# First output group of a three-layer macaron kernel taken by all eight token tiles at once, nine weight slabs resident, x loaded by one queue

### What is the reference?

```python
x = x + 0.5 * ffn(layernorm(x), qweight, scales, scaled_zeros, bias)   # w = q*scale + zero
x = x + attn(layernorm(x), mask, weight, bias)                         # w = weight * block_on
x = x + 0.5 * ffn(layernorm(x), qweight, scales, scaled_zeros, bias)
```

### What was edited?

The first layer takes groups 0 to 6 with all eight tiles, so two passes' worth of slabs (32) are not loaded and prepared a second time. In the first pass nine slabs stay resident: the ring's eight buffers and U[1], which holds the scales of odd groups later. As each token tile comes in, its four transposes are followed by its matmuls with the slabs that are ready (4 for tile 0, then 6, 8 and 9; earlier tiles catch up). After tile 7 the remaining seven slabs run as an ordinary pass.

VectorE normalises half of each of these tiles (ScalarE did all), ScalarE does all the copies of the transposes to xnT (VectorE did half), and GpSimd prepares three of the nine slabs. The tiles of x are loaded by SP alone, where SP and ScalarE each loaded half. GpSimd adds the bias for the first pass right after its three slabs.

```diff
-PASSES = ([(0, 0, A), (0, 1, A), (0, 0, B), (0, 1, B)] + [(0, og, ALL) for og in range(2, 7)]
-          + [(0, 7, A), (0, 7, B)]
+PASSES = ([(0, og, ALL) for og in range(7)] + [(0, 7, A), (0, 7, B)]
...
+HEAD = 9
+SLOT = [s if s < HEAD else s - HEAD if s < 16 else s % RING for s in range(NS)]
...
+POOL_PREP = (3, 5, 7)
+READY = (4, 6, 8, 9, 9, 9, 9, 9)
...
+    buf = ring + [U[1]]
...
         for t in range(8):
-            for c in (0, 2):
+            for c in range(4):
                 s.dma_start(out=res(t, 1024 * c, 1024),
                             in_=x_in[128 * t:128 * (t + 1), 1024 * c:1024 * (c + 1)]
                             ).then_inc(sX[t][c], 16)
...
-        for t in range(8):
-            for c in (1, 3):
-                a.dma_start(out=res(t, 1024 * c, 1024),
-                            in_=x_in[128 * t:128 * (t + 1), 1024 * c:1024 * (c + 1)]
-                            ).then_inc(sX[t][c], 16)
+        a.wait_ge(vEps, 1)
+        a.activation(junk[:], epsc[:], AF.Sqrt)
...
-        normalise(0)
-        normalise(1)
+        for t in range(8):
+            ln, n = t // 4, 4 * (t % 4)
+            deviation(ln, (t,))
+            apply(ln, n)
+            apply(ln, n + 1)
+            for k in range(4):
+                copy_out(ln, n + k)
...
+        def prep(s):
+            w3 = buf[SLOT[s]].rearrange("p (x c) -> p x c", c=512)
+            g.wait_ge(sW[SLOT[s]], 16)
+            g.wait_ge(sSZ[0], 16)
+            g.tensor_tensor(w3, w3, bass.AP(U[0], 0, [[1024, 128], [0, 2], [1, 512]]),
+                            ALU.mult).then_inc(gMul, 1)
+            g.wait_ge(gMul, POOL_PREP.index(s) + 1)
+            g.tensor_tensor(w3, w3, bass.AP(U[0], 512, [[1024, 128], [0, 2], [1, 512]]),
+                            ALU.add).then_inc(gPrep, 1)
...
         load_sz(0, 0)
-        for s in range(RING):
+        for s in range(4):
             load(s)
-        load_sz(0, 1)
+        g.wait_ge(sX[0][3], 16)
+        for s in range(4, HEAD):
+            load(s)
+        for s in POOL_PREP:
+            prep(s)
+        for i in range(8):
+            add_bias(0, i)
         for p, (layer, og, tiles) in enumerate(PASSES):
-            for j in range(16):
+            for j in range(1 if p == 0 else 0, 16):
                 load(16 * p + j + RING)
-                if j == 2 and p + 1 < NP:
+                if j == (9 if p == 0 else 2) and p + 1 < NP:
                     nl, no, _ = PASSES[p + 1]
-                    if nl != 1 and FIRST[nl, no] == p + 1 and not (nl == 0 and no < 2):
+                    if nl != 1 and FIRST[nl, no] == p + 1:
                         load_sz(nl, no)
...
+        def pair(s, t):
+            j = s % 16
+            for kk in range(2):
+                kt = 2 * j + kk
+                ins = t_.matmul(ps[:, 512 * t:512 * (t + 1)],
+                                xnT[:, D * t + 128 * kt:D * t + 128 * (kt + 1)],
+                                buf[SLOT[s]][:, 512 * kk:512 * (kk + 1)],
+                                start=(kt == 0), stop=(kt == 31))
+            if j == 15:
+                ins.then_inc(tTile, 1)
+            return ins
...
+        def head(s, t):
+            slab_ready(t_, s)
+            copied(t_, t // 4, 4 * (t % 4) + (3 if t >= 6 else s // 4))
+            ins = pair(s, t)
+            if t == 7:
+                ins.then_inc(tSlab, 1)
+        for t in range(8):
+            ln, n = t // 4, 4 * (t % 4)
+            transposes(ln, n)
+            if t:
+                for s in range(READY[t - 1], READY[t]):
+                    for u in range(t):
+                        head(s, u)
+            transposes(ln, n + 1)
+            if t < 6:
+                for s in range(min(4, READY[t])):
+                    head(s, t)
+                transposes(ln, n + 2)
+                for s in range(4, min(8, READY[t])):
+                    head(s, t)
+                transposes(ln, n + 3)
+                for s in range(8, READY[t]):
+                    head(s, t)
+            elif t == 6:
+                transposes(ln, n + 2)
+                transposes(ln, n + 3)
+                for s in range(3):
+                    head(s, 6)
+            else:
+                for s in range(3, 6):
+                    head(s, 6)
+                transposes(ln, n + 2)
+                for s in range(6, HEAD):
+                    head(s, 6)
+                transposes(ln, n + 3)
+                for s in range(HEAD):
+                    head(s, 7)
+        for j in range(HEAD, 16):
+            slab(0, j)
+        for p in range(1, NP):
...
+        def apply(t, k):
+            ln, n = t // 4, 4 * (t % 4) + k
+            v.wait_ge(vNmi, t + 1)
+            v.wait_ge(tTr, 4 * t + k - 1)
+            v.tensor_scalar(xnb[k % 2][:], res(t, 1024 * k, 1024), mv[:, 2 * t:2 * t + 1],
+                            istd[:, t:t + 1], ALU.subtract, ALU.mult).then_inc(vApp, 1)
...
         v.memset(epsc[:], EPS).then_inc(vEps, 1)
-        for t in range(4):
+        prep(0)
+        prep(1)
+        for t in range(8):
             for c in range(8):
                 x_stats(t, c)
-            finish(0, (t,))
-            if t:
-                copy_out(0, 4 * t - 3)
-                copy_out(0, 4 * t - 1)
-            if t in (1, 2):
-                for s in range(4 * t - 4, 4 * t):
-                    prep(s)
-        copy_out(0, 13)
-        copy_out(0, 15)
-        for s in range(RING, 32 + LA):
+                if t and c in (3, 5):
+                    apply(t - 1, 2 + c // 4)
+            aggregate(t // 4, (t,))
+            if t < 4:
+                prep((2, 4, 6, 8)[t])
+            scales(t // 4, (t,))
+        apply(7, 2)
+        apply(7, 3)
+        for s in range(HEAD, 16 + LA):
             prep(s)
-            q = s - RING - (4 if s >= 20 else 0)
-            if q < 16 and not 16 <= s < 20:
-                x_stats(4 + q // 4, 2 * (q % 4))
-                x_stats(4 + q // 4, 2 * (q % 4) + 1)
-                if q % 4 == 3:
-                    finish(1, (4 + q // 4,))
-            for n in range(1, 15, 2):
-                if s == tr_slab(n) + 3:
-                    copy_out(1, n)
-            if s == 16 + LA - 1:
-                adds(0)
-            if 24 <= s < 28:
-                late_stats(1, s - 24)
-        copy_out(1, 15)
-        adds(1)
+        adds(0)
         m = 0
-        for p in range(2, NP):
+        for p in range(1, NP):
             layer, og, tiles = PASSES[p]
             ln = LN_IN.get(p)
             if ln is not None:
-                finish(ln, A if ln % 2 == 0 else B)
+                aggregate(ln, A if ln % 2 == 0 else B)
+                scales(ln, A if ln % 2 == 0 else B)
             if p == FIRST[0, 7]:
                 block_mask()
             for j in range(LA, 16 + LA):
```

More of the change, by code:

```diff
@@ L32 @@
 LA = 4
+HEAD = 9
+SLOT = [s if s < HEAD else s - HEAD if s < 16 else s % RING for s in range(NS)]
+PREV = [max([r for r in range(s) if SLOT[r] == SLOT[s]], default=None) for s in range(NS)]
+USE = [sum(1 for r in range(s + 1) if SLOT[r] == SLOT[s]) for s in range(NS)]
+POOL_PREP = (3, 5, 7)
+READY = (4, 6, 8, 9, 9, 9, 9, 9)
 EV = {}
@@ L46 @@
 STATS_NOW = {FIRST[0, 7], LAST[0, 7], FIRST[1, 7], LAST[1, 7]}
-N_TILE = len(EV)
 def pass_end(p):
@@ L93, in build_nc @@
     epsc = E(nc.sbuf_tensor("epsc", [128, 1], F32))
+    junk = E(nc.sbuf_tensor("junk", [128, 1], F32))
     idn_sb = E(nc.sbuf_tensor("idn_sb", [128, 128], BF16))
@@ L112, in build_nc @@
     sX = [[sem(f"sX{t}_{c}") for c in range(4)] for t in range(8)]
-    sW = [sem(f"sW{i}") for i in range(RING)]
+    sW = [sem(f"sW{i}") for i in range(HEAD)]
     sSZ = [sem(f"sSZ{i}") for i in range(2)]
@@ L127, in build_nc @@
     aApp = sem("aApp")
+    vApp = sem("vApp")
     tTr = sem("tTr")
@@ L132, in build_nc @@
     vPrep = sem("vPrep")
+    gMul = sem("gMul")
+    gPrep = sem("gPrep")
     tSlab = sem("tSlab")
@@ L152, in slab_done, with slab_ready, applied, copied @@
             eng.wait_ge(tSlab, 15 * p + j + 1)
+    def slab_ready(eng, s):
+        pool = sum(1 for r in POOL_PREP if r <= s)
+        if s in POOL_PREP or s == HEAD:
+            eng.wait_ge(gPrep, pool)
+        if s not in POOL_PREP:
+            eng.wait_ge(vPrep, s + 1 - pool)
     def ln_tile(ln, n):
         return 4 * (ln % 2) + n // 4, n % 4, 16 * ln + n
-    def tr_slab(n):
-        return 12 + 5 * (n // 4) + n % 4
     def tr_bank(ln, n):
+        t, k, _ = ln_tile(ln, n)
+        if ln < 2:
+            return 7 if t == 7 else 6 + k % 2
         return 4 * (ln % 2) + 2 * ((n // 4) % 2) + n % 2
-    def xt_val(ln, n):
-        return 8 * ln + 2 * (n // 4) + (n % 4) // 2 + 1
+    def applied(eng, ln, n):
+        t, k, N = ln_tile(ln, n)
+        if ln < 2 and k >= 2:
+            eng.wait_ge(vApp, 2 * t + k - 1)
+        else:
+            eng.wait_ge(aApp, 2 * t + k + 1 if ln < 2 else N - 15)
+    def copied(eng, ln, n):
+        _, k, N = ln_tile(ln, n)
+        if ln < 2:
```

(98 more changed lines are left out.)

### Where does the old version spend its time?

One profiled execution on the slowest core, in us unless ns is written; L12 is line 12 of the kernel. 1 busy time (PEld: TensorE's weight loads), 2 busy tenths in 40 slices (PEclk: granted clock), 3 DMA queues, 4 the chain that ended last, 5 costly groups with the idle time before them and its releaser, 6 DMA issues.

```text
span 1528.7 us, 20253 instructions; the slowest of 8 cores (1521.6 to 1528.7 us)
## 1 busy us (share of the span) xinstructions
PE 1398.9 (92%) x6777; PEld 654.7 (43%) x6912; DVE 1042.4 (68%) x1346; ACT 165.6 (11%) x157; POOL 546.9 (36%) x712
## 2 busy tenths in 40 slices
PE   0387899999999989999999999998899999999998
PEld 0243334444444445444444444445434444444443
DVE  2778999879878896545455455567886665666663
ACT  1533100000000046200000000016600000000000
POOL 1033443244334433323432432443344334324422
PEclk9998999999999999999999999999999999999999
DMA  9832455545545447765555555595363442443442
GB/s 245 271 118 82 126 148 149 146 144 147 150 141 154 136 110 117 112 98 84 84 76 84 84 78 84 84 153 116 107 177 85 145 140 82 145 145 94 127 138 76
DMA packets 100324, 190.24 MB, mean 124 GB/s; under 512 B 11264, under 2 KB 12416, under 8 KB 100224
## 3 DMA queue, kind: packets, MB, share of 16 engines
q0 software_dynamic: 71424, 130.06, 38.9%
q10 hardware_dynamic: 16128, 33.56, 7.1%
q1 hardware_dynamic: 12672, 25.34, 5.4%
HBM read 176.19 MB, written 16.91 MB: 126 GB/s over the span
## 4 chain that ended last, share of the span: by engine, by line
PE 77%; DVE 11%; issue 6%; ACTq 2%; DMA 2%; ACT 2%; DVEq 1%; POOLq 0%
PE ps L357 74%; DVE ring L405 5%; DVE stats L425 3%; PE psT L337 2%; ACTq L218 2%; ACT xnb L241 1%; DMA ring<-wl 1%; DVE R L419 1%; DVE ring L408 1%; DMA ring<-ql 1%; DVE xnT L454 1%; DVE mv L442 0%; DVE R L417 0%; ACT std L229 0%; DVE istd L446 0%
## 5 line engine op out<-in xcount | busy, mean ns | idle before, releaser
L357 PE MATMUL ps<-ring,xnT 128*128 128x512 bf16 x6009 | 1350.7, 383 | 30.3 <-DVE ring L408 11.3
L357 PEld LDWEIGHTS ps<-ring,xnT 128*128 128x128 bf16 x6144 | 601.5, 99 | 751.2 <-issue 58.4
L291 POOL DMA_DIRECT2D ring<-ql x320 | 174.7, 547 | 641.3 <-PE ps L357 621.7
L408 DVE TENSOR_TENSOR ring<-ring,U 128x1024 bf16<-128x1024 bf16 x320 | 314.9, 984 | 33.7 <-DVE ring L405 0.5
L405 DVE TENSOR_TENSOR ring<-ring,U 128x1024 bf16<-128x1024 bf16 x320 | 261.7, 818 | 99.3 <-DMA ring<-ql 98.9
L399 DVE TENSOR_TENSOR ring<-ring,U 128x1024 bf16<-128x1024 bf16 x160 | 173.6, 1094 | 156.1 <-DMA ring<-wl 155.8
L303 POOL TENSOR_TENSOR R<-R,bias 128x512 f32<-128x512 f32 x192 | 248.7, 1296 | 8.2 <-POOL bias L299 4.5
L291 POOL DMA_DIRECT2D ring<-wl x160 | 87.1, 544 | 305.1 <-PE ps L357 302.9
L337 PE MATMUL psT<-idn_sb,xnb 128*128 128x128 bf16 x768 | 66.8, 240 | 94.5 <-ACT xnb L241 65.3
L425 DVE BATCH_NORM_STATS2 stats<-R 128x6 f32<-128x512 f32 x192 | 127.1, 683 | 14.8 <-DMA R<-x_in 14.8
L419 DVE SCALAR_TENSOR_TENSOR R<-ps,R 128x512 f32<-128x512 f32 x128 | 78.6, 680 | 78.1 <-PE ps L357 78.1
(11 more groups left out here) (8 smaller groups left out, 5.1 us busy)
## 6 DMA issues: line engine op xcount, KB each, us to landing
ring<-ql POOLq DMA_DIRECT2D x320, 256.0 KB, 2.7
ring<-wl POOLq DMA_DIRECT2D x160, 256.0 KB, 4.2
mb<-mask ACTq DMA_DIRECT2D x64, 256.0 KB, 2.9
R<-x_in ACTq DMA_DIRECT2D x16, 512.0 KB, 36.2
R<-x_in SPq DMA_DIRECT2D x16, 512.0 KB, 38.5
y<-R SPq DMA_DIRECT2D x32, 256.0 KB, 2.9
y<-R ACTq DMA_DIRECT2D x32, 256.0 KB, 3.3
bias<-fb SPq DMA_DIRECT2D x20, 256.0 KB, 4.3
```

The source lines that it names most:

```text
L291: g.dma_start(out=ring[s % RING][:], in_=src[16 * og + s % 16]).then_inc(sW[s % RING], 16)
L357: ins = t_.matmul(ps[:, 512 * t:512 * (t + 1)], xnT[:, D * t + 128 * kt:D * t + 128 * (kt + 1)], ring[s % RING][:, 512 * kk:512 * (kk + 1) ...
L408: v.tensor_tensor(w3, w3, bass.AP(U[og % 2], 512, [[1024, 128], [0, 2], [1, 512]]), ALU.add).then_inc(vPrep, 1)
```

### How fast was the old version?

| | before |
|---|---|
| median of 3 runs | 1530.05 us (1529.67 to 1530.62) |
| the profiled execution's own time | 1530.28 us |
| span of its slowest core | 1528.7 us |
| TensorE matmul busy | 1398.9 us, 92% |
| VectorE busy | 1042.4 us, 68% |
| ScalarE busy / GpSimd busy | 165.6 us, 11% / 546.9 us, 36% |
| DMA, mean | 124 GB/s |

### Faster or slower?

The kernel now needs 1.5% less time.

The changed kernel takes 1507.81 us, where the kernel before takes 1530.34 us: a ratio of 0.985, 95% interval 0.9827 to 0.9872, or 22.5 us. Each median here is over all runs of a kernel, among which some are in a slower state of the chip; ratios use the fast runs alone (1505.79 to 1508.06 us after, 1529.67 to 1530.62 us before), whose medians lie up to 0.4 us lower. I had said 1475 us and a range of 1462 to 1490 us; the way was right, and the size of the gain was less than half of what I forecast. A change of less than 2% counts as the same in my chances, so this is the case to which I gave 0.02.

A forecast was written before the change was run, and what follows sets the result against it. VectorE was taken to bound the head: 6 + 77 us, then 13 and 2 us, make 98 us. Group 1 then ends at 180 us, 53 us before 233 us: 1530 - 53 = 1477, stated as 1475 us (1462 to 1490).

The forecast's parts named there:

- the first two groups are far from TensorE's limit before: Groups 0 and 1: done only at 233 us, though their 512 matmuls need 112 us at TensorE's rate.
- one queue keeps pace with two: Loading of x: the two queues were busy together 57 us of 90 us, so a single queue should keep pace.
- The rival that I named: Loading of x: SP's queue alone takes 140 us, group 1 ends at 242 us, 1539 us in all; slower had chance 0.05.
- later passes are unchanged: Passes after group 1: they stay as before, so the 53 us won by then remain, 1530 - 53 = 1477 us.
- What then sets the end is VectorE, until tile 7 is normalised: Head: VectorE's statistics, slabs, normalising and small operations sum to 77 us; it is through at about 83 us.
- the 53 us: End of group 1: predicted at 180 us, 53 us before the 233 us of the kernel before.
- VectorE's start: Start of the head: 6 us until the first chunk of x, when VectorE begins.
- VectorE's stretch from its first statistics to tile 7's scales: Head: statistics 43.6 us, six slabs 9.6 us, normalising at most 19.8 us, small operations some 4 us; 77 us.
- Tile 7's transposes, copies and matmuls: End of the head: transposes and copies one behind another, and matmuls with nine slabs, add an estimated 13 us.
- The refill of the ring after them: After tile 7's matmuls: a ninth-slab refill adds 2 us, which brings the sum to 98 us.
- From there to the end of group 1: After the head: seven slabs at 3.5 us, 1.5 us for the sums and a pass of 56.1 us, ending at 180 us.
- my 233 us: Kernel before: groups 0 and 1 are done at 233 us, when the last of their sums are added.

### Why the gain was right in direction and less than half in size

The main cause of the gain is the new order of the first two output groups, with the head that goes with it. With two queues for x as before and all else of the change, the kernel took 1512.3 us for 1530.3 us, 18.0 us less; how this divides among the fewer preparations, the earlier matmuls and the new shares of ScalarE and GpSimd was not tried. The kernel before prepared 71 slabs on VectorE in its first 240 us, 1.6 us each, and reached its first matmul of a pass at 79.5 us; the changed one prepares 34 until the end of group 1 and has its first matmuls at 32 us. Loading x on SP alone brings another 4.5 us; on the kernel before it brought 10.1 us. There ScalarE issued loads until 33 us and everything waited for its first deviation; here VectorE holds the first tile until 28 us anyway.

The largest part of the missing gain that a run gave back is a circle of engines in the head (the time until all eight tiles have met the nine resident slabs): 11.3 of the 33 us between 1475 and 1507.8 us. I had taken VectorE's own work for the limit there. ScalarE, in its program's order, copies all four transposes of a tile before it takes the deviation of the next; the fourth transpose stands behind TensorE's matmuls for the tile; so TensorE sits idle for 2.9 to 3.4 us a tile. When ScalarE took the next tile's deviation and first quarter ahead of the fourth copy, and nothing else was changed, the kernel fell from 1507.8 to 1496.6 us, with VectorE's work the same.

Point by point:

- That the first two groups are far from TensorE's limit before, and that 32 preparations fall away, held.
- That one queue keeps pace with two held as well: all of x was in by about 70 us, before by about 72 us. The rival that I named, x by one queue in 140 us and a slower kernel, didn't come about.
- That later passes are unchanged held: the mean of the cores was 25.3 us ahead at group 6 and 26.2 us at the end. The slowest core's lead was 24.5 us in the profiled runs, because the cores lie 13.6 us apart after and 7.1 us before; it was 22.5 us in the medians, since the profiled run after was the fastest of its kernel. At group 6 they were 6.1 and 5.6 us apart; why they part later was not tried.
- "What then sets the end is VectorE, until tile 7 is normalised" is the step that failed. My sum took VectorE's busy times as the length of the head and had 98 us for the start of the ordinary slabs (the last seven of group 0); it was 121.4 us, and these 23.4 us are most of the 30.5 us that are missing of the 53 us. They are, in the order of the sum:
  - VectorE's start: 17.6 us for 6 us (11.6 us). It prepares two slabs first, which land at 13.1 and 16.0 us, but x itself is no earlier by much: tile 0 was whole at 16.7 us. With tile 0's statistics ahead of these slabs the time fell by 2.9 us only, and VectorE waited 10.3 us for x in place of the slabs. So most of this term is the arrival of the first loads, and I had taken the first chunk's landing for that of a tile.
  - VectorE's stretch from its first statistics to tile 7's scales: 85.2 us for 77 us (8.2 us). It waited 13.3 us of this for ScalarE's deviations and 2.9 us for transposes; the other 69 us are less than I charged (normalising took 0.918 us a quarter, for my bound of 1.237 us). I summed the busy times of one engine and never followed a tile around the engines.
  - Tile 7's transposes, copies and matmuls: 15.1 us for 13 us. The refill of the ring after them: 3.6 us for 2 us. Right, a little small.
- From there to the end of group 1 it took 84.4 us for my 82 us; TensorE's granted clock was 0.50 in the first of this, from 122 to 126 us. Another 3.0 us are in the mark that I started from: I read my 233 us on the slowest core, and that core's sums of the third group began 3.0 us behind the mean of the cores.
- The circle costs more than VectorE's waits show. With ScalarE's order changed these waits fell by 6.0 us, from 13.3 to 7.3 us, and 11.3 us came back.

What stays open: with ScalarE's order changed and tile 0's statistics ahead of the first slabs the kernel took 1494.4 us, still 19 us above my 1475 us. About 11 us of these are lost before the sums of group 0, which began at 133.5 us in the mean of the cores, where my sum has 122.5 us (98 us and seven slabs). The trace of that run has the circle in it, shortened, x's arrival at the start (VectorE waits 11.1 us for it), and TensorE's lower clock; how the rest divides among them was not tried.

### What carries over to other kernels?

When a change interleaves two stages that ran one behind the other, the sum of one engine's busy time is no forecast of the stage: draw the round trip of one tile through all engines, in each engine's program order, and ask which instruction stands behind work that it doesn't need. An engine that does both the last step of one tile and the first step of the next should be given the next tile's first step earlier. And two parts of a change that cure the same wait are worth less together than apart (10.1 us for the queue alone, 4.5 us beside the rest).

### What did the runs show of the hardware?

In the head of the changed kernel TensorE's granted clock falls again and again, though not after every gap. After 3.37 us idle, tile 2's first eight transposes and eight matmuls in the trace, then the next eight matmuls; then the first transposes and matmuls of tile 3, after the same 3.37 us, and the first matmuls of tile 4, after 2.94 us and two shorter gaps (start us, us, engine):

```profile
51.85 1.01 PE L393 MATMUL psT<-idn_sb,xnb 128*128 128x128 bf16 x8 [3.37 <-ACT xnb L269]
52.66 3.20 PE L402 MATMUL ps<-ring,xnT 128*128 128x512 bf16 x8
...
56.14 1.89 PE L402 MATMUL ps<-ring,xnT 128*128 128x512 bf16 x8
...
64.02 0.61 PE L393 MATMUL psT<-idn_sb,xnb 128*128 128x128 bf16 x8 [3.37 <-ACT xnb L269]
64.46 1.46 PE L402 MATMUL ps<-U,xnT 128*128 128x512 bf16 x6
...
76.11 3.39 PE L402 MATMUL ps<-ring,xnT 128*128 128x512 bf16 x8 [0.29 <-ACT xnT L275]
```

The table by stretch has the means (stretch and length, busy us and instructions of PE, PEld, DVE, ACT and POOL, then granted clock, DMA share and GB/s):

```profile
0.00:20.00 20.00, 0.00 (x0) 0.00 (x0) 5.19 (x10) 1.49 (x2) 5.66 (x14) 1.00 0.87 221
20.00:40.00 20.00, 6.21 (x40) 3.54 (x40) 19.18 (x26) 6.96 (x9) 13.54 (x6) 0.96 1.06 334
40.00:60.00 20.00, 15.38 (x96) 8.84 (x97) 15.88 (x28) 11.91 (x12) 0.00 (x0) 0.79 1.01 309
...
140.00:160.00 20.00, 20.00 (x95) 9.03 (x94) 16.01 (x27) 0.00 (x0) 3.77 (x8) 1.00 0.30 93
```

The clock's mean is 0.79 in one of these stretches, between its two levels of 1.2 and 2.4 GHz, and 1.00 once nothing stops TensorE. In stretches of 2 us it was 0.50 from 52 to 54 us (tile 2) and from 76 to 78 us (tile 4), but 1.00 from 64 to 72 us (tile 3). So a gap of 3 us on this chain can cost more than 3 us: the first eight matmuls of tile 2 took 1.3 us longer than the next eight, those of tile 4 1.5 us, while tile 3 lost nothing. The Trainium skill, "TensorE: Matmul & The Clock Gate", section "HAM oscillation — how this bites in real kernels", describes this form: a wait between two tiles of work lets the clock fall, and every tile starts cold. The trace agrees for tiles 2 and 4, and differs for tile 3.

The same table shows a slow start of the loads: 221 GB/s in the first 20 us, and 309 to 334 GB/s in the next 40 us.

VectorE's preparation of a slab slows down where GpSimd prepares another at the same time. First VectorE, then GpSimd, in the changed kernel:

```profile
16.95 0.69 DVE L506 TENSOR_TENSOR ring<-ring,U 128x1024 bf16<-128x1024 bf16 x1
...
22.79 2.54 DVE L503 TENSOR_TENSOR ring<-ring,U 128x1024 bf16<-128x1024 bf16 x1
25.43 2.42 DVE L506 TENSOR_TENSOR ring<-ring,U 128x1024 bf16<-128x1024 bf16 x1
```

```profile
22.67 2.11 POOL L331 TENSOR_TENSOR ring<-ring,U 128x1024 bf16<-128x1024 bf16 x1 [2.79 <-DMA ring<-ql]
24.92 2.38 POOL L334 TENSOR_TENSOR ring<-ring,U 128x1024 bf16<-128x1024 bf16 x1
```

Alone the addition took 0.69 us; beside GpSimd's operations of 2.11 and 2.38 us VectorE's took 2.54 and 2.42 us, each ending 0.55 us after GpSimd's. The Trainium skill, "SBUF — State Buffer", section "SBUF: two separate sides", has a VectorE operation with two SBUF inputs and a GpSimd operation that reads SBUF exclude each other for the whole instruction. The trace agrees, in durations; what the kernel would take with all nine slabs on VectorE was not tried.
